# Copies of the edge attributes issued from ScalarE at the head, and the sort test in the weights' block

## The edit

ScalarE issues the copies of the edge attributes as the first thing of the program, in `load_weights`. Each of the ten copies of 1.28 MB is written as 625 pieces of 2 KB (four rows of 512 bytes), where before it was given as 2500 rows in one run. The sort test and the three small copies of the keys go to the head of the same block on SyncE, VectorE and TensorE. The block of the sort test in `order_edges` is gone; what is left there is the read of the flag and the branch. The scratch tensors of the test live with those of the weights, and the flag is now kept for the whole program.

```diff
@@ -154,6 +154,7 @@
     m.ones = m.sb("ones", [128, 128])
     m.ones16 = m.sb("ones16", [128, 128], BF16)
     m.b3parts = m.sb("b3_parts", [128, ROWS], BF16)
+    m.flag = m.sb("unsorted", [1, 1], I32)
     early = ExitStack()
     b3rest = [early.enter_context(nc.sbuf_tensor(f"b3_rest{k}", [128, D], F32)) for k in range(2)]
     b3piece = [early.enter_context(nc.sbuf_tensor(f"b3_piece{k}", [128, D], BF16)) for k in range(3)]
@@ -166,9 +167,36 @@
     s_t, s_c, s_b = m.sem("w_turned"), m.sem("w_copied"), m.sem("w_gate_bias")
     m.passed = m.sem("passed")
     s_b3 = m.sem("w_b3_parts")
+
+    E = m.E
+    SPAN = E // EP
+    COPIES = 10
+    m.sorted = {k: nc.dram_tensor("sorted_" + k, [E, 1], I32, kind="Internal").ap() for k in ("dst", "src", "edge_type_9")}
+    m.edge = {k: t.rearrange("e o -> (e o)") for k, t in m.sorted.items()}
+    m.edge["ea"] = nc.dram_tensor("sorted_edge_attr", [E + 128 - EP, D], F32, kind="Internal").ap()
+    m.ea_copied = 16 * (COPIES + 1)
+    m.s_ea = m.nc.alloc_semaphore("edge_attr_copied")
+    d = early.enter_context(nc.sbuf_tensor("order_keys", [EP, SPAN], I32))
+    late = early.enter_context(nc.sbuf_tensor("order_descents", [EP, SPAN], F32))
+    b = early.enter_context(nc.sbuf_tensor("order_borders", [EP - 1, 2], I32))
+    blate = early.enter_context(nc.sbuf_tensor("order_border_descents", [EP - 1, 1], F32))
+    total = early.enter_context(nc.sbuf_tensor("order_descents_of_row", [EP, 1], F32))
+    s_d, s_v, s_f, s_k = m.sem("o_keys"), m.sem("o_dve"), m.sem("o_pe"), m.sem("o_copied")
     with nc.Block() as block:
+        @block.scalar
+        def _(act):
+            for k in range(COPIES):
+                r = slice(k * E // COPIES, (k + 1) * E // COPIES)
+                to, rows = (t[r, :].rearrange("(a b c) f -> b a (c f)", b=5, c=4) for t in (m.edge["ea"], a["edge_attr_128"]))
+                act.dma_start(to, rows).then_inc(m.s_ea, 16)
+            act.dma_start(m.edge["ea"][E:, :], a["edge_attr_128"][0:128 - EP, :]).then_inc(m.s_ea, 16)
+
         @block.sync
         def _(sp):
+            sp.dma_start(d[:], a["dst"].rearrange("(p t) -> p t", p=EP)).then_inc(s_d, 16)
+            sp.dma_start(b[:], a["dst"][SPAN - 1:SPAN - 1 + (EP - 1) * SPAN].rearrange("(p t) -> p t", t=SPAN)[:, 0:2]).then_inc(s_d, 16)
+            for k in m.sorted:
+                sp.dma_start(m.edge[k].rearrange("(p t) -> p t", p=EP), a[k].rearrange("(p t) -> p t", p=EP)).then_inc(s_k, 16)
             for k, (_, ap, part) in enumerate(mats):
                 sp.dma_start(raw[:, k, :], ap[part * D:(part + 1) * D, :]).then_inc(s_in, 16)
             for k, (_, ap, part) in enumerate(cols):
@@ -183,6 +211,7 @@
                 sp.dma_start(m.embed[k * TYPES:(k + 1) * TYPES, :], piece[k][:]).then_inc(s_in, 16)
                 sp.dma_start(m.type_id[k * TYPES:(k + 1) * TYPES, :], ids[:]).then_inc(s_in, 16)
             sp.wait_ge(s_in, 16 * (len(mats) + len(cols) + 10))
+            sp.wait_ge(s_k, 48)
 
         @block.gpsimd
         def _(pool):
@@ -198,8 +227,12 @@
 
         @block.tensor
         def _(pe):
+            pe.wait_ge(s_ms, 6)
+            pe.wait_ge(s_v, 3)
+            nc.tensor.matmul(m.bank[7][0:1, 0:1], total[:], m.ones[0:EP, 0:1], start=True, stop=False)
+            nc.tensor.matmul(m.bank[7][0:1, 0:1], blate[:], m.ones[0:EP - 1, 0:1], start=False, stop=True).then_inc(s_f, 1)
             pe.wait_ge(s_id, 1)
-
+            pe.wait_ge(s_v, 4)
             pe.wait_ge(s_in, 16 * (len(mats) + len(cols) + 4))
             for k in range(len(mats)):
                 if k >= 8:
@@ -208,6 +241,14 @@
 
         @block.vector
         def _(dve):
+            dve.wait_ge(s_d, 32)
+            nc.vector.tensor_tensor(late[:, 0:SPAN - 1], d[:, 1:SPAN], d[:, 0:SPAN - 1], ALU.is_lt).then_inc(s_v, 1)
+            nc.vector.tensor_tensor(blate[:], b[:, 1:2], b[:, 0:1], ALU.is_lt).then_inc(s_v, 1)
+            dve.wait_ge(s_v, 2)
+            nc.vector.tensor_reduce(total[:], late[:, 0:SPAN - 1], op=ALU.add, axis=AX.X).then_inc(s_v, 1)
+            dve.wait_ge(s_f, 1)
+            nc.vector.tensor_scalar(m.flag[:], m.bank[7][0:1, 0:1], 1.0, None, ALU.min).then_inc(s_v, 1)
+            dve.wait_ge(s_v, 4)
             for k in range(len(mats)):
                 dve.wait_ge(s_t, k + 1)
                 nc.vector.tensor_copy(m.WT[:, k, :], m.bank[k % 8][:, 0:128]).then_inc(s_c, 1)
@@ -583,50 +624,10 @@
     E = m.E
     T = E // EP
     n = T // TILE
-    SPAN = E // EP
     PIECE = E // 5
-    COPIES = 10
-    tables = {k: nc.dram_tensor("sorted_" + k, [E, 1], I32, kind="Internal").ap() for k in ("dst", "src", "edge_type_9")}
-    m.edge = {k: t.rearrange("e o -> (e o)") for k, t in tables.items()}
-    m.edge["ea"] = nc.dram_tensor("sorted_edge_attr", [E + 128 - EP, D], F32, kind="Internal").ap()
-    m.ea_copied = 16 * (COPIES + 1)
-    m.s_ea = m.nc.alloc_semaphore("edge_attr_copied")
+    tables = m.sorted
     with Phase(m, "order") as P:
-        d, late = P.sb("keys", [EP, SPAN], I32), P.sb("descents", [EP, SPAN])
-        b, blate = P.sb("borders", [EP - 1, 2], I32), P.sb("border_descents", [EP - 1, 1])
-        total, flag = P.sb("descents_of_row", [EP, 1]), P.sb("unsorted", [1, 1], I32)
-        s_d, s_v, s_t, s_c = P.sem("keys"), P.sem("dve"), P.sem("pe"), P.sem("copied")
-        with nc.Block() as block:
-            @block.sync
-            def _(sp):
-                sp.dma_start(d[:], a["dst"].rearrange("(p t) -> p t", p=EP)).then_inc(s_d, 16)
-                sp.dma_start(b[:], a["dst"][SPAN - 1:SPAN - 1 + (EP - 1) * SPAN].rearrange("(p t) -> p t", t=SPAN)[:, 0:2]).then_inc(s_d, 16)
-                for k in ("dst", "src", "edge_type_9"):
-                    sp.dma_start(m.edge[k].rearrange("(p t) -> p t", p=EP), a[k].rearrange("(p t) -> p t", p=EP)).then_inc(s_c, 16)
-                for k in range(COPIES):
-                    r = slice(k * E // COPIES, (k + 1) * E // COPIES)
-                    sp.dma_start(m.edge["ea"][r, :], a["edge_attr_128"][r, :]).then_inc(m.s_ea, 16)
-                sp.dma_start(m.edge["ea"][E:, :], a["edge_attr_128"][0:128 - EP, :]).then_inc(m.s_ea, 16)
-                sp.wait_ge(s_c, 48)
-
-            @block.vector
-            def _(dve):
-                dve.wait_ge(s_d, 32)
-                nc.vector.tensor_tensor(late[:, 0:SPAN - 1], d[:, 1:SPAN], d[:, 0:SPAN - 1], ALU.is_lt).then_inc(s_v, 1)
-                nc.vector.tensor_tensor(blate[:], b[:, 1:2], b[:, 0:1], ALU.is_lt).then_inc(s_v, 1)
-                dve.wait_ge(s_v, 2)
-                nc.vector.tensor_reduce(total[:], late[:, 0:SPAN - 1], op=ALU.add, axis=AX.X).then_inc(s_v, 1)
-                dve.wait_ge(s_t, 1)
-                nc.vector.tensor_scalar(flag[:], m.bank[0][0:1, 0:1], 1.0, None, ALU.min).then_inc(s_v, 1)
-                dve.wait_ge(s_v, 4)
-
-            @block.tensor
-            def _(pe):
-                pe.wait_ge(s_v, 3)
-                nc.tensor.matmul(m.bank[0][0:1, 0:1], total[:], m.ones[0:EP, 0:1], start=True, stop=False)
-                nc.tensor.matmul(m.bank[0][0:1, 0:1], blate[:], m.ones[0:EP - 1, 0:1], start=False, stop=True).then_inc(s_t, 1)
-
-        unsorted = nc.values_load(flag[0:1, 0:1], min_val=0, max_val=1)
+        unsorted = nc.values_load(m.flag[0:1, 0:1], min_val=0, max_val=1)
 
         keys, less = P.sb("all_keys", [EP, E]), P.sb("less", [EP, PIECE])
         raw = P.sb("raw_keys", [EP, PIECE], I32)
```

## What the kernel has to compute

```python
edge_index = jnp.stack([src, dst])
h = jnp.maximum(_layernorm(x, axis=-1), 0.0)
x = x + _L0_gnn_ref(h, src, dst, ...)                    # three SAGE layers
h = jnp.maximum(_layernorm(x, axis=-1), 0.0)
x = x + _L1_gnn_ref(h, edge_attr_128, src, dst, ...)     # both directions, batch norm
h = jnp.maximum(_layernorm(x, axis=-1), 0.0)
x = x + _L2_gnn_ref(h, edge_index, edge_type_9, 100000, ...)   # GRU
h = jnp.maximum(_layernorm(x, axis=-1), 0.0)
x = x + _L3_gnn_ref(h, L3_gnn_W, L3_gnn_b, edge_index)
```

## Where the time went without the edit

| quantity | us |
|---|---|
| median of 3 runs | 5942.0 |
| lowest and highest run | 5934.94, 5949.29 |
| the profiled execution | 5937.81 |
| its span in the trace | 5936.1 |
| PE busy / DVE busy / POOL busy | 4546.6 / 4002.2 / 3686.2 |
| granted clock of TensorE, mean of the span | 0.868 |

### Its profile

One profiled execution on the slowest core, in us unless ns is written; L12 is line 12 of the kernel. 1 busy time (PEld: TensorE's weight loads), 2 busy tenths in 40 slices (PEclk: granted clock), 3 DMA queues, 4 the chain that ended last, 5 costly groups with the idle time before them and its releaser, 6 DMA issues. The chain is left out here.

```text
span 5936.1 us, 109947 instructions
## 1 busy us (share of the span) xinstructions
PE 4546.6 (77%) x24681; PEld 3377.0 (57%) x24851; DVE 4002.2 (67%) x15228; ACT 2957.0 (50%) x6894; POOL 3686.2 (62%) x3909
## 2 busy tenths in 40 slices
PE   3894956668998998735767745989999997777675
PEld 1573644446686687634655523876666664333675
DVE  4884855555785687844358737759999997666552
ACT  0494755553684585533211100548888884444432
POOL 0466667760570372075777831758888877887587
PEclk9997977779999999955999978559999997889897
DMA  3363546668887887854677678544444444443564
GB/s 104 125 212 108 184 150 210 207 197 266 279 290 251 283 292 257 294 148 151 234 222 156 129 168 220 157 139 171 171 171 171 171 143 150 123 126 107 128 120 65
DMA packets 701876, 1075.70 MB, mean 181 GB/s; under 512 B 101651, under 2 KB 384517, under 8 KB 701340
## 3 DMA queue, kind: packets, MB, share of 16 engines
q1 hardware_dynamic: 528090, 833.70, 42.6%
q0 software_dynamic: 137600, 175.02, 14.3%
q10 hardware_dynamic: 36000, 64.94, 2.9%
HBM read 652.09 MB, written 443.26 MB: 185 GB/s over the span
## 5 line engine op out<-in xcount | busy, mean ns | idle before, releaser
L1097 POOL DMA_INDIRECT G_x<-node_table,G_idx x400 | 396.3, 991 | 569.1 <-ACT G_idx L1083 448.0
L1097 POOL DMA_INDIRECT G_V<-layer_rows,G_idx x400 | 381.5, 954 | 124.1 <-issue 111.8
L1126 PE MATMUL bank<-first_last_indicators,G_V 125*128 (+1 forms) x1600 | 273.3, 293 | 179.5 <-DVE G_V L1774 179.4
L1126 PEld LDWEIGHTS bank<-first_last_indicators,G_V 125*128 125x128 f32 x1600 | 277.5, 261 | 183.6 <-issue 130.9
L1954 POOL DMA_INDIRECT node_table<-H_out,H_idx x200 | 324.3, 1622 | 91.8 <-issue 56.9
L1954 POOL DMA_INDIRECT out<-O_out,O_idx x200 | 316.7, 1583 | 104.0 <-issue 59.9
L1474 PE MATMUL bank<-B_S,B_V 127*128 127x125 f32 x2000 | 290.9, 291 | 80.0 <-DVE B_S L1450 37.4
L2726 ACT ACTIVATE P_h<-P_x,P_nb,P_rs 128x128 f32<-128x128 f32 x784 | 320.2, 479 | 0.0
L1474 PEld LDWEIGHTS bank<-B_S,B_V 127*128 127x128 f32 x2000 | 261.0, 203 | 100.7 <-issue 74.9
L2645 POOL TENSOR_TENSOR P_gA<-P_x,bn_scale 128x512 f32<-128x512 f32 x196 | 250.7, 1279 | 65.8 <-DMA P_x<-node_table 42.2
L1078 POOL COPY G_idx<-i_tb 128x4 int32 (+1 forms) x100 | 20.8, 209 | 428.1 <-POOLq L257 427.6
(11 more groups left out here) (486 smaller groups left out, 14848.4 us busy)
## 6 DMA issues: line engine op xcount, KB each, us to landing
P_x<-node_table SPq DMA_DIRECT2D x196, 512.0 KB
B_V<-values SPq DMA_DIRECT2D x250, 256.0 KB, 4.5
BN_g<-node_table SPq DMA_DIRECT2D x195, 256.0 KB
out<-P_out SPq DMA_DIRECT2D x195, 256.0 KB
node_table<-G_xg SPq DMA_DIRECT2D x97, 512.0 KB
values<-G_V SPq DMA_DIRECT2D x150, 256.0 KB
layer_rows<-A_a SPq DMA_DIRECT2D x100, 256.0 KB, 3.2
layer_rows<-B_rows SPq DMA_DIRECT2D x100, 256.0 KB
```

The source lines that it names most:

```text
L1097: pool.indirect_dma_start(out=rows[u][:, c, :], out_offset=None, in_=table, in_offset=bass.IndirectOffsetOnAxis(ap=idx[u][:, c:c + 1], axi ...
L1126: last = nc.tensor.matmul(m.bank[7][:, bass.ds((i * TILE + c) * 2, 2)], V[0:EP, c, :], m.ind[0:EP, bass.ds(i * TILE + c, 1), :].rearrange( ...
```

## A guess before measuring

SyncE's chain of loads was taken to bound the first 82 us. Weights near 38 us + 12 + 3 + about 8 put the first cast near 61 us, not 81.9: 5942 - 21 = 5921 us, 8 in 10 between 5906 and 5939.

## Timing with the edit

Slower: a run takes 0.54% more time than it did.

| | before | after |
|---|---|---|
| median of 5 runs, us | 5942.0 | 5979.54 |
| lowest and highest run, us | 5934.94, 5949.29 | 5968.69, 5980.03 |
| profiled execution / its span, us | 5937.81 / 5936.1 | 5979.74 / 5978.0 |
| first cast of edges_setup starts, us | 81.86 | 113.98 |
| first copy of the positions' blocks (es_c_pos) starts, us | 209.1 | 241.5 |

The ratio after to before is 1.0054, with an interval from 1.0043 to 1.0066: about 32 us slower, where 21 us faster was forecast.

A forecast was written before the change was run, and what follows sets the result against it.

The forecast's parts named there:

- The bottleneck: First 82 us: SyncE's chain of loads bounds the head; edges_setup's first cast, at 81.9 us, waited 34.5 us for a transfer.
- The rate of the copies: Edge attributes' copies, started near 1 us: 12.8 MB at 284 GB/s need 45 us, ending near 46; 2 KB pieces cost no rate.
- ScalarE holding the block: Weights' block at the head: ScalarE may hold it open until its issues are taken; no size given.
- The weights: Head: weights share the DMA engines with the copies and land at about 36 to 40 us instead of 20.6.
- The small terms: Before the first cast: flag read and barrier about 3 us, edges_setup's loads about 8 us; everything behind moves by the same.
- The way to the other side: Head: tiny packets queue behind 2 KB ones, weights land near 75 us, cast near 98, time about 5958; slower by over 0.2%: 0.07.

## Review

### Why the prediction was wrong

**The bottleneck: right.** It held that the first 82 us are bound by the chain of loads, with the first cast of `edges_setup` waiting for loads stuck behind the edge attributes' copies. In the kernel before this cast waited 34.5 us for a transfer, while the DMA engines were 90% busy at 284 GB/s.

**The rate of the copies: wrong, and this is the step that failed.** The prediction took 284 GB/s from the kernel before for copies in the new form, so that 12.8 MB would be over near 46 us. It supported that with the packets of ScalarE's queue, which move 1.8 KB at a time at about 377 GB/s. The row of that queue speaks of the size of a packet, and there it was right: a busy engine moved 25.6 GB/s in packets of 2 KB, against about 20 GB/s in the packets of 40 KB of before. It says nothing about how many engines share a transfer. Each copy of the changed kernel is ordered as 5 by 125 pieces, and it kept 5 of the 16 engines busy (never fewer than five packets in flight, a share of 32.8%), so the copies ran at 128 GB/s and their last packet ended at 111 us. By the rule in the Trainium skill, "DMA: Bandwidth & Descriptors", section "Why a DMA increments its semaphore by 16 and not by 1", an outer size of 5 gives five engines; this could have been worked out from the diff.

**ScalarE holding the block: named, but given no term.** This is how the wrong rate reached the time. The prediction said that ScalarE may hold the block open until its issues are taken, and then summed the block's end as weights plus 12 us, near 50 us. SyncE had indeed issued its last load at 49.4 us, but ScalarE issued until 101.9 us. Its issues took 10.1 us each, the time in which 1.28 MB drain at 128 GB/s. Nothing needs the copies' data until far later, but every engine waits at the end of the block for the one that issues them.

**The weights: the number came true, by luck in part.** They were expected at 36 to 40 us, a figure that the prediction gave without a sum, beside copies at 284 GB/s; they landed at 39.0 us beside copies at 128 GB/s on five engines. With the same pieces of 2 KB on all 16 engines they landed at 49.8 us, and beside copies given whole, as before the change, but from ScalarE at the head, at 56.0 us; only on ten engines, at 255 GB/s, was it again 39.1 us. So with copies that use all 16 engines, as those of before did, the weights come 10 to 16 us past the range that the prediction gave them.

**The small terms: right.** The flag read and the barrier were estimated at 3 us and took 3.3 (101.9 to 105.2 us). The loads of `edges_setup` were estimated at 8 us and took 8.8. That the head's difference passes to the end unchanged holds within the noise: 32.1 us at the first cast, 32.4 us at the next stage, a ratio of 1.0054, which is 32 us. With 101.9 us in place of 50 us for the end of the block the prediction's own sum puts the first cast at 101.9 + 3 + 8 = 112.9 us, 31 us later than before, and the time at 5973 us; 5979.54 was measured, and the interval of the ratio is 26 to 39 us.

**The way to the other side** that the prediction named, 5958 us, had the copies run slower in pieces. They did run slower, but by the number of engines and not by the size of the pieces. It also had the weights landing only with the copies, near 75 us, which did not happen; they landed at 39.0 us.

**The main cause of the measured outcome** is that the copies in their new form run on 5 of 16 DMA engines, and hold ScalarE and with it the block. It is shown from both sides. With that form given to the copies of the kernel before, on SyncE at their old place, they ran at the same 128 GB/s and the time rose to 6008.67 us, against 5944.88 us for the kernel before in the same rounds. With the form changed to 10 by 125 pieces of the same 2 KB, in 5 transfers instead of 10, the copies ran at 255 GB/s on 10 engines, ScalarE was free at 51.4 us instead of 101.9, `edges_setup` issued its first load 48.7 us earlier, and the kernel took 5931.25 us, 0.24% less than before. That last run also shows what the early start was worth once its copies run: the first cast at 63.9 us, 18.0 us before the 81.9 of the kernel before, where 21 us were forecast; of these 17.2 us are left at the first copy of the positions' blocks and 15.6 us at the first gather of the first layer, and 14 us in the time by its ratio (8 to 20). With the sort test moved and the copies left whole on SyncE the kernel took 5948.18 us, a ratio of 1.0007 with 1 in its interval, and the first cast came at 81.2 us against 81.9: the move of the test plays no part that can be measured.

### What to carry to other kernels

When a diff changes the shape of a transfer, work out first how many engines it is spread over, from the size of its outermost dimension, and only then its rate. Here an outer size of 5 ran on five engines, 10 on ten and 16 on sixteen, and 125, large as it is, on five again; the copies of before, 2500 rows that lie in one run, used all 16. In a profile it looks like a DMA share that stands flat at a fraction such as 0.33 while an issuer is stuck. An idle engine is not a free place for issues: if its issues are held up, as ScalarE's were until 101.9 us, it holds the end of the block for all. So keep what it issues small, or let the transfers drain fast.

### What the runs showed of the hardware

- One engine moves packets of 2 KB at 25.6 GB/s (one every 80 ns) and packets of 40 KB at about 20 GB/s, from one place of device memory to another; where little else ran, the copies' rate was this times the number of engines, 128 GB/s on five and 255 GB/s on ten.
- An issue can take as long as a transfer. ScalarE's ten issues took 0.60 to 0.75 us each when the copies were whole (6.75 us for ten) and 10.1 us each (median) in 625 pieces on five engines. With 12 copies of 512 pieces on 16 engines they took 35.1 us in all.
- The size of the packets on one queue decides how small loads on another fare. The keys of the sort test landed at 3.7 us beside packets of 2 KB on five engines, at 3.9 us beside such packets on all 16, and at 42.0 us beside packets of 40 KB on all 16, though they were issued at the same time.
- More engines for the copies was not better for the end. On 10 engines the weights landed at 39.1 us, the same as on 5 (39.0 us); on 16 they landed at 49.8 us, and the kernel took 5935.9 us instead of 5931.25 us, a difference near the noise (their ratios to the kernel before, 0.9987 and 0.9976, have intervals that overlap). Why five and ten give the same was not tested; that the loads suffer where the copies leave no engine free is read from the issue times and was not isolated.
